# Unnormalised exponentials turned on VectorE and moved by DMA, in an attention and routed-expert layer

**Profile.** The page is one execution under the profiler, slowest core; times in us unless marked ns, Lnnn a source line. Parts: engine busy times, 40 slices in busy tenths (PEclk is TensorE's granted clock), DMA queues, the critical chain, the costliest instruction groups (busy, mean ns, idle before and its releaser), DMA issues. The chain is left out here.

```text
span 2395.2 us, 48585 instructions
## 1 busy us (share of the span) xinstructions
PE 2188.5 (91%) x16176; PEld 1471.6 (61%) x16176; DVE 1938.0 (81%) x4182; ACT 1105.3 (46%) x3105; POOL 903.1 (38%) x753
## 2 busy tenths in 40 slices
PE   5899999989999999999999999999999889179999
PEld 3566666656666666666666666666666544147666
DVE  4478778987998899789978987899888779877776
ACT  2455555545554555455545555555555477000000
POOL 1354444444544444445444444454444400000000
PEclk9899999999999999999999999999999999579999
DMA  4000000000000000000000000000000278035443
GB/s 107 1 2 2 1 6 4 2 4 6 4 2 5 8 2 1 5 8 2 1 4 8 2 2 4 8 2 2 4 8 1 87 272 305 25 109 143 138 136 95
DMA packets 54421, 91.21 MB, mean 38 GB/s; under 512 B 8416, under 2 KB 15328, under 8 KB 53920
## 3 DMA queue, kind: packets, MB, share of 16 engines
q1 hardware_dynamic: 35744, 54.52, 6.9%
q10 hardware_dynamic: 18432, 33.56, 4.8%
HBM read 47.17 MB, written 39.32 MB: 36 GB/s over the span
## 5 line engine op out<-in xcount | busy, mean ns | idle before, releaser
L448 POOL TENSOR_TENSOR prob<-prob,rec 128x768 f32<-128x768 f32 (+3 forms) x480 | 621.3, 1295 | 550.9 <-DVE rec L1489 550.8
L654 ACT ACTIVATE prob<-banks,nmax 128x384 f32<-128x384 f32 (+3 forms) x960 | 506.6, 534 | 429.3 <-DVE nmax L1480 427.7
L1480 DVE TENSOR_REDUCE nmax<-banks 128x2 f32<-128x768 f32 (+3 forms) x512 | 417.2, 815 | 101.2 <-PE banks L961 99.4
L975 PEld LDWEIGHTS banks<-cst,prob 128*128 128x128 f32 x2496 | 287.9, 143 | 185.1 <-issue 108.4
L975 PE MATMUL banks<-cst,prob 128*128 128x128 f32 x2496 | 362.6, 278 | 37.6 <-DVE pTe L1499 16.9
L959 PE MATMUL banks<-k3T,qT 128*128 128x128 f32 (+3 forms) x1024 | 390.0, 463 | 0.0
L959 PE MATMUL banks<-k1T,qT 128*128 128x128 f32 (+3 forms) x1024 | 373.2, 446 | 16.9 <-issue 16.7
L1499 DVE COPY pTo<-banks 128x512 f32<-128x512 f32 (+1 forms) x256 | 243.4, 951 | 73.6 <-PE banks L975 72.1
L454 POOL TENSOR_TENSOR qk<-ra,rb 128x512 f32<-128x512 f32 x128 | 173.8, 1358 | 276.9 <-DVE rb L1365 276.9
L961 PE MATMUL banks<-maskb,identb 128*128 128x128 bf16 x1024 | 225.1, 220 | 0.0
L959 PEld LDWEIGHTS banks<-k3T,qT 128*128 128x128 f32 x1024 | 155.7, 192 | 87.9 <-issue 71.2
(11 more groups left out here) (260 smaller groups left out, 3483.5 us busy)
## 6 DMA issues: line engine op xcount, KB each, us to landing
silu_dram<-pTo SPq DMA_DIRECT2D x128, 256.0 KB, 2.1
pTo<-silu_dram ACTq DMA_DIRECT2D x128, 256.0 KB, 2.6
x2dram<-attT SPq DMA_DIRECT2D x7, 256.0 KB, 2.0
x2nT<-x2dram SPq DMA_DIRECT2D x1, 1792.0 KB, 15.2
prob<-prob SPq DMA_DIRECT2D x48, 32.0 KB, 1.9
wide<-in_w_up SPq DMA_DIRECT2D x1, 1024.0 KB, 5.0
wide<-in_w_gt SPq DMA_DIRECT2D x1, 1024.0 KB, 7.3
out_x<-xn SPq DMA_DIRECT2D x4, 256.0 KB, 4.0
```

The lines of the kernel that those rows point to most:

```text
L448: pool.tensor_tensor(p, p, rec[:, u % 2].unsqueeze(2).to_broadcast([P, 2, span(u)]), ALU.mult)\
L654: ins = act.activation(probs(u)[:, a], score_tiles(u)[:, a], ACT.Exp, bias=nmax[:, u % 2, a:a + 1], accum_out=den[:, u % 2, a:a + 1])
L975: mm = pe.transpose(turn_tiles(u)[:, a, tile(kb)], probs(u)[:, a, tile(kb)], ident)
L1480: dve.tensor_reduce(nmax[:, u % 2], score_tiles(u), AX.X, ALU.max, negate=True).then_inc(maxed.sem, 1)
```

**Timings so far.**

- median of 3 runs: 2396.2 us
- profiled execution: 2397.41 us, its span 2395.2 us
- busy over the span: TensorE 2188.5 us (91%), VectorE 1938.0 (81%), ScalarE 1105.3 (46%), GpSimd 903.1 (38%)
- granted TensorE clock, mean: 0.966 of full speed
- DMA over the span: 91.21 MB, 38 GB/s; 1 to 8 GB/s during the attention, 109 to 143 GB/s in the expert tiles at the end, at most 305 GB/s in one of 40 slices, when spilled tiles and weights are loaded
- loads of the spilled 256 KB tiles: median 2.6 us from issue to landing

**Reference program.**

```python
x = x + attention(layernorm(x))     # 16 heads in 4 groups of 4; all f32
#   a1 = causal softmax(q k1^T / sqrt(96)) v1      shared rotary key
#   a2 = softmax(q ks^T / sqrt(96)) vs             32 selected tokens
#   a3 = causal softmax(q kw^T / sqrt(96)) vw      own key of each head
#   out = (g0 a1 + g1 a2 + g2 a3) @ w_proj
#   q, k1, ks, kw carry rotary embeddings on 64 of 96 features
x = x + experts(layernorm(x))
#   router softmax; per expert the tokens are sorted in groups of 64, the best
#   1024 groups of (group, expert) stay; fs = kept scores / (their sum + 1e-6)
#   h = silu(x Wup + bup) * (x Wgate + bgate) * fs ;  out = h Wdown + fs bdown
```

**Patch.** The exponentials stay unnormalised. VectorE transposes them in 32x32 blocks from SBUF to SBUF ("flip"), and for each query tile 16 transfers on the SyncE queue put the blocks into place, instead of TensorE's transposes and VectorE's copies out of PSUM. The value products go into a bank per query tile with a column block per branch. The reciprocals of the four heads' sums are made over 32 columns each, transposed by two TensorE transposes, copied out by ScalarE, and VectorE multiplies both branch sums by them; GpSimd adds the branches. For units of 384 and 512 keys the two branches' scores are handed over one bank at a time, each with a row maximum and a wait of its own. The rotary products move from VectorE to GpSimd. In the expert tiles the routing factors are stored to DRAM and spread over the hidden rows by one 256 KB broadcast load per tile, in a ring of four, in place of the bf16 matmul; the splitting into bf16 parts falls away. Slots of sorting passes, projections and router steps are moved to other units.

```diff
@@ -41,14 +41,16 @@
 BUDGET = NTOK // GROUP * TOPK
 HT = EXPERTS * HID // P
 EPT = P // HID
-SORT = 32
+FRING = 4
+SQ = 32
 NBLK = B // 2
 EPS_LN, EPS_RMS, EPS_DEN = 1e-5, 1e-6, 1e-6
 MASKED = -1e30
 N_P, N_S, N_T = 47, 2, 21
 NARROW = NU // 2
+NPIECE = NARROW + 2 * (NU - NARROW)
 RING = 8
-UP_BANKS = [0, 1, 2, 5]
+UP_BANKS = [0, 1, 2, 3]
...
         prob = sb("prob", [P, 3, 2, T])
         probx = sb("probx", [P, 2, P])
         nmax = sb("nmax", [P, 2, 2])
-        den = sb("den", [P, 2, 2])
-        rec = sb("rec", [P, 2, 2])
-        pTe = sb("pTe", [P, HPG, 2, (TT - 1) * P])
-        pTo = sb("pTo", [P, HPG, 2, TT * P])
-        attT = sb("attT", [P, T])
+        den = sb("den", [P, 2, HPG, 2])
+        rec = sb("rec", [P, 2, HPG, VD])
+        scaledT = sb("scaledT", [P, 2, P])
+        pTe = sb("pTe", [P, P // SQ, HPG * 2 * (TT - 1), SQ])
+        pTo = sb("pTo", [P, P // SQ, HPG * 2 * TT, SQ])
+        flipE = sb("flipE", [P, P // SQ, HPG * 2 * (TT - 1), SQ])
+        flipO = sb("flipO", [P, P // SQ, HPG * 2 * TT, SQ])
+        attT = sb("attT", [P, 2, T])
         ptok = sb("ptok", [P, TT, EXPERTS])
-        probT = sb("probT", [EXPERTS, T])
         parts = [sb(f"parts{i}", [P, T // 2]) for i in range(2)]
-        runs = [sb(f"runs{i}", [EXPERTS, T]) for i in range(2)]
+        kept = [sb(f"kept{i}", [P, T]) for i in range(2)]
+        runs, probT = [t[EXPERTS:P] for t in kept], kept[0][0:EXPERTS]
         x2dram = nc.dram_tensor("x2dram", (B, P, T), F32, kind="Internal").ap()
         score_dram = nc.dram_tensor("score_dram", (B, EXPERTS, T), F32, kind="Internal").ap()
         silu_dram = nc.dram_tensor("silu_dram", (NBLK, 2 * HT, P, T), F32, kind="Internal").ap()
+        f_dram = nc.dram_tensor("f_dram", (2, EXPERTS, HALF), F32, kind="Internal").ap()
         sorted_dram = nc.dram_tensor("sorted_dram", (B, EXPERTS, T), F32, kind="Internal").ap()
...
         def probs(u):
             if u == 3:
                 return probx[:]
-            return prob[:, u % 3 if u < 3 else (u - 4) % 3, :, 0:span(u)]
+            slot = u % 3 if u < 3 else (u - 4) % 3
+            return prob[:, slot].rearrange("p a c -> p (a c)")[:, 0:2 * span(u)].rearrange("p (a c) -> p a c", a=2)
+
+        def piece(u, a):
+
+            return u if u < NARROW else NARROW + 2 * (u - NARROW) + a
+
+        def values(qt):
+
+            return bank(4 if qt % 2 else 6)
...
         def score_tiles(u):
 
@@ -223,15 +237,13 @@
                 return bank(s).rearrange("p (a c) -> p a c", a=2)[:, :, 0:span(u)]
             return banks[:, s:s + 2, 0:span(u)]
 
-        def turn_tiles(u):
-
-            if u < NARROW:
-                return bank(4 + u % 2).rearrange("p (a c) -> p a c", a=2)[:, :, 0:span(u)]
-            return banks[:, 4:6, 0:span(u)]
+        def flipped_tile(qt):
+
+            return (flipO if qt % 2 else flipE)[:, :, 0:HPG * 2 * (qt + 1)]
 
         def turned_tile(qt):
-            return pTo if qt % 2 else pTe
-
+
+            return (pTo if qt % 2 else pTe)[:, :, 0:HPG * 2 * (qt + 1)]
...
+            def move(it, qt):
+
+                sp.wait_ge(flipped.sem, flipped.at(it, (qt + 1) * HPG))
+                for i in range(P // SQ):
+                    for j in range(P // SQ):
+                        sp.dma_start(turned_tile(qt)[j * SQ:(j + 1) * SQ, i], flipped_tile(qt)[i * SQ:(i + 1) * SQ, j])\
+                            .then_inc(moved[qt].sem, 16)
+
...
+            def spread(jj, n):
+
+                half, m = divmod(n, HT)
+                sp.wait_ge(h_ready.sem, h_ready.at(jj, n + 1 - FRING))
+                rows = f_dram[half, m * EPT:(m + 1) * EPT, bass.ds(jj * T, T)]
+                sp.dma_start(f_slot(n), rows.unsqueeze(1).to_broadcast([EPT, HID, T]))\
+                    .then_inc(f_back[n % FRING].sem, 16)
+
...
-            def normalise(it, u):
-                pool.wait_ge(rec_ready.sem, rec_ready.at(it, u + 1))
-                p = probs(u)
-                pool.tensor_tensor(p, p, rec[:, u % 2].unsqueeze(2).to_broadcast([P, 2, span(u)]), ALU.mult)\
-                    .then_inc(normed.sem, 1)
-
+            def rope(src, cosine, sine, a, b_):
+
+                H = ROPE // 2
+                pool.tensor_tensor(a, src, cosine, ALU.mult)
+                pool.tensor_tensor(b_[..., 0:H], src[..., H:ROPE], sine[..., 0:H], ALU.mult)
+                return pool.tensor_tensor(b_[..., H:ROPE], src[..., 0:H], sine[..., H:ROPE], ALU.mult)
+
+            def table(name):
+                return K(name).rearrange("p (t c) -> p t c", t=TT)
+
+            def rope_heads(S, t):
+                pool.wait_ge(act_k.sem, act_k.at(S, t + 1))
+                if t > 0:
+                    pool.wait_ge(rope_sum.sem, rope_sum.at(S, t))
+                else:
+                    pool.wait_ge(ks_sum.sem, ks_sum.at(S - 1, 1))
+                cs = table("ropeC")[:, t:t + 1].to_broadcast([P, 2 * HPG, ROPE])
+                sn = table("ropeS")[:, t:t + 1].to_broadcast([P, 2 * HPG, ROPE])
+                rope(qk[:, t % 2, :, KVL:KVL + ROPE], cs, sn, ra[:], rb[:]).then_inc(rope_ab.sem, 1)
 
             def sum_heads(S, t):
                 pool.wait_ge(rope_ab.sem, rope_ab.at(S, t + 1))
                 pool.tensor_tensor(qk[:, t % 2, :, KVL:KVL + ROPE], ra[:], rb[:], ALU.add).then_inc(rope_sum.sem, 1)
+
+            def rope_selected(S):
+                pool.wait_ge(act_sel.sem, act_sel.at(S, 1))
+                pool.wait_ge(rope_sum.sem, rope_sum.at(S, TT))
+                cs = table("ropeC")[0:KEEP, 0:1].to_broadcast([KEEP, HPG, ROPE])
+                sn = table("ropeS")[0:KEEP, 0:1].to_broadcast([KEEP, HPG, ROPE])
+                rope(ksraw[:, :, 0:ROPE], cs, sn, ra[0:KEEP, 0:HPG], rb[0:KEEP, 0:HPG]).then_inc(ks_ab.sem, 1)
 
             def sum_selected(S):
                 pool.wait_ge(ks_ab.sem, ks_ab.at(S, 1))
                 pool.tensor_tensor(kstok[0:KEEP, :, KVL:KVL + ROPE], ra[0:KEEP, 0:HPG], rb[0:KEEP, 0:HPG], ALU.add)\
                     .then_inc(ks_sum.sem, 1)
+
+            def add_branches(it, par, qt):
+
+                rows = attT[:, par, qt * P:(qt + 1) * P]
+                pool.wait_ge(selv_ready.sem, selv_ready.at(it, 1))
+                pool.wait_ge(scaled.sem, scaled.at(it, qt + 1))
+                pool.tensor_tensor(rows, rows, scaledT[:, 0], ALU.add).then_inc(half_added.sem, 1)
+                pool.wait_ge(half_added.sem, half_added.at(it, qt + 1))
+                pool.tensor_tensor(rows, rows, scaledT[:, 1], ALU.add).then_inc(att_ready.sem, 1)
 
...
@@ -645,26 +728,41 @@
 
 
             def exponentials(it, u, first):
-                act.wait_ge(maxed.sem, maxed.at(it, u + 1))
+                qt, h = divmod(u, HPG)
                 if u >= 3:
-                    act.wait_ge(turned.sem, turned.at(it, u - 2))
+                    act.wait_ge(flipped.sem, flipped.at(it, u - 2))
                 elif not first:
-                    act.wait_ge(turned.sem, turned.at(it - 1, NU + u - 2))
+                    act.wait_ge(flipped.sem, flipped.at(it - 1, NU + u - 2))
+                if h == 0 and qt >= 2:
+                    act.wait_ge(rec_ready.sem, rec_ready.at(it, qt - 1))
+                elif h == 0 and not first:
+                    act.wait_ge(rec_ready.sem, rec_ready.at(it - 1, qt + 3))
                 for a in range(2):
+                    act.wait_ge(maxed.sem, maxed.at(it, piece(u, a) + 1))
                     ins = act.activation(probs(u)[:, a], score_tiles(u)[:, a], ACT.Exp,
-                                         bias=nmax[:, u % 2, a:a + 1], accum_out=den[:, u % 2, a:a + 1])
-                ins.then_inc(weighed.sem, 1)
-
-            def att_out(it, tb=None):
-                act.wait_ge(summed.sem, summed.at(it, TT))
+                                         bias=nmax[:, u % 2, a:a + 1], accum_out=den[:, qt % 2, h, a:a + 1])
+                    if a == 1 or u >= NARROW:
+                        ins.then_inc(weighed.sem, 1)
+
+            def rec_out(it, qt):
+                act.wait_ge(rec_spread.sem, rec_spread.at(it, qt + 1))
+                if not (isinstance(it, int) and it == 0 and qt == 0):
+                    act.wait_ge(att_ready.sem, att_ready.at(it, qt))
+                act.activation(scaledT[:].rearrange("p a c -> p (a c)"), values(qt)[:, 2 * P:], ACT.Copy)\
+                    .then_inc(rec_back.sem, 1)
+
...
@@ -950,56 +1053,58 @@
                     pe.wait_ge(act_tk.sem, act_tk.at(it, TT))
                     if g == 0:
                         pe.wait_ge(k1T_ready.sem, k1T_ready.at(b, 1))
-                if u >= 2:
-                    pe.wait_ge(weighed.sem, weighed.at(it, u - 1))
-                elif not first:
-                    pe.wait_ge(weighed.sem, weighed.at(it - 1, NU + u - 1))
                 out_ = score_tiles(u)
                 for a, keys in ((0, k1T), (1, k3T[:, par, h])):
+                    if a == 0 or u >= NARROW + 2:
+                        if u >= 2:
```

(197 more changed lines are left out.)

325 lines of the change are left out of this document (161 added, 164 removed).

**Outcome.** The edit cost 10.8% of the run time.

The changed kernel takes 2655.2 us (median of 4 runs, 2651.38 to 2661.13) against 2397.9 us (median of 4 runs of the kernel before): a ratio of 1.1076, 95% interval 1.1049 to 1.1104. The profiled execution took 2661.13 us, its span is 2659.3 us.

What follows compares the result with a forecast made beforehand. TensorE and VectorE were to bound the attention, level at 45 us a group, 50 with unevenness: 269 us gained, perhaps 15 in the expert tiles, some microseconds lost at the attention's end; sum about 2120, predicted 2130 us, range 2050 to 2270.

Steps and rivals of the forecast that it cites:

- 269 us gained in the attention: Attention: 50 us a group expected instead of 58.4, 8.4 us less, times 32 groups.
- a little in the expert tiles: Expert tiles: spreading matmul (34.3 us for 90 tiles) goes; doubled reads at about 250 GB/s leave perhaps 15 us gain.
- The prediction's fear: Expert tiles: broadcast loads slow them by 40 us, part of the about 2490 us case; slower had chance 0.06.
- Split row maxima, wider reciprocals and the scaling: Attention, VectorE: together add about 4 us a group, against 2.5 us of small reciprocals removed.
- The average over a group: Attention: TensorE and VectorE level at 45 us a group; 50 expected because sorting makes VectorE uneven between groups.
- TensorE's work at the old clock: Attention: 55.4 us a group loses 11.4 of transposes, regains 1.2 for eight small ones, leaving 45.3.
- The flip at the copy's price: Attention, VectorE: a flip costs what the copy it replaces did, 1.22 us for 1024 columns.
- the moves, 5.2 MB a group, off the path: Attention: moves need some 105 GB/s, below the 305 GB/s the kernel reaches elsewhere.
- GpSimd light enough for the rotary work: Attention: GpSimd loses normalising, gains rotary work, stays near 27 us a group at 1365 ns for 512 columns.
- The prediction's rival: Attention: moves or GpSimd rotary chains (some 17 us) too late for TensorE, 60 us a group; slower had chance 0.06.

**Why the prediction was wrong.**

The prediction said 2130 us, by 269 us gained in the attention and a little in the expert tiles. It came out 257 us slower than before instead of 268 faster.

**Main cause.** The new loads of the routing factors keep only four of the sixteen DMA engines busy. The load's outer dimension is the 4 experts of a tile, and with nothing else moving the DMA share was 0.25 at 92 GB/s. A tile takes 3.5 us (446.7 us for 128) instead of 2.1, which is 175 of the 264 us by which the span grew. With each load issued as four loads of 32 partitions, same bytes and same rows, the kernel took 2502.3 instead of 2655.2 us, and the share rose to 0.91. The Trainium skill says this in "DMA: Bandwidth & Descriptors", section "Rules for kernel authors": an outermost dimension smaller than 16 confines a transfer to at most that many engines. The shares of 0.25 and 0.91 agree.

**The step that failed there.** The prediction priced the load by bytes: the doubled reads of a tile, some 250 GB/s, were to leave a gain of perhaps 15 us for 128 tiles. The shape of the load was not priced. The rate was 92 GB/s for the loads alone, 154 with the reloads of the spilled tiles. Even when spread, the loads are not free: the DMA share was 0.91 at 227 GB/s, and the expert tiles stayed 24 us longer than before. The prediction's fear, that these loads would slow the expert tiles by 40 us, was of the right kind and a quarter of the size.

**The second cause: the attention lost 82 us instead of gaining 269.** Three steps of the sum failed.

- *The price of the wide reciprocals.* "Split row maxima, wider reciprocals and the scaling" were to add 4 us a group. The reciprocals alone cost 7.0: 919 ns for 128 columns, eight a group. The trace before had the price, in these rows of VectorE's reciprocals by shape:

```profile
L1489 DVE RECIPROCAL rec<-den 128x2 f32<-128x2 f32 x512 | 80.7, 158 | 46.5 <-ACT prob L654 26.6 <-issue 9.9 <-ACT probx L654 6.7
L1471 DVE RECIPROCAL n<-n 128x16 f32<-128x16 f32 x32 | 8.1, 253 | 1.1
```

  From 2 to 16 columns is 95 ns, 6.8 ns a column: 128 columns are about 1 us, several times a product's or a copy's price. With reciprocals over 8 columns (195 ns) in their place the kernel took 2598.9 us, 56 us less.

- *The average over a group.* The prediction took the total of a group, 45 us for TensorE and for VectorE alike, and added 5 us for stalls. But a group has a half of narrow units (128 and 256 keys), with more work for TensorE, and a half of wide units (384 and 512 keys), now with more for VectorE, and with two score buffers neither engine can run far ahead from one into the other (so the kernel reads; no run changed the buffers). Averaged over 24 groups, the rotary products left the narrow half, where VectorE now idles (busy 19.7 of 27.4 us, before 25.1 of 29.5); TensorE, with less to transpose but the value products of the larger query tiles, was busy 25.9 us of it. The wide half got the reciprocals, the scaling and most sorting passes: VectorE went from 24.9 to 32.2 us and the half from 28.9 to 34.5. So 2.1 us were won and 5.6 lost. With the small reciprocals, 2.7 us less of VectorE's work in each half shortened the wide one by 2.1 us and the narrow one by 0.2.

  Even the two halves are an average. With the rotary products of queries and window keys back on VectorE, the narrow halves of a batch's first two groups took 1.1 us more for 5.5 us more of its work, those of the last two 5.0 and 5.5 us more for 5.5 and 6.6. So TensorE paces the first two only. That is why moving ten sorting passes of a batch out of the wide halves won nothing (2659.9 us): the wide halves got 9.9 us shorter, but the narrow half of the fourth group, which took the passes, grew by 11.7 us for 12.2 us more of VectorE's work.

- *TensorE's work at the old clock.* It was forecast at 45 us a group, the old work less the transposes, and showed 51.6. Its granted clock averaged 0.90 over the steady stretch, a mixture of its levels of 2.4 and 1.2 GHz, where it had been 0.99; in the wide half of a batch's fourth group, where it was busy 25.7 of 39.3 us, it was 0.81. The same score products over 512 keys took 680 ns on average instead of 606, before and after:

```profile
L959 PE MATMUL banks<-k1T,qT 128*128 128x512 f32 x152 | 79.7, 606 | 0.0
L1065 PE MATMUL banks<-k1T,qT 128*128 128x512 f32 x144 | 85.8, 680 | 34.2 <-ACT prob L742 34.0
```

  What the lower clock cost the time by itself was not isolated.

**What was right.** The flip at the copy's price (1235 against 1218 ns); the moves, 5.2 MB a group, off the path (VectorE's flips waited 1.4 us for them in 1110 us, and in the four groups of one batch they had landed 2.3 us or more before the value products that read them); GpSimd light enough for the rotary work. The prediction's rival, that its chains come too late, does not explain the loss: with the products of queries and window keys back on VectorE the kernel took 2694.4 us, 39 us more. A group did take more than the 60 us that this rival gave it (61.7), but for other reasons.

**What stays open.** With the loads split by expert row and the small reciprocals together the kernel takes 2452.7 us, still 54 more than before the change. In that kernel VectorE is busy 29.5 of 32.4 us in the wide half, and 24.9 of 28.9 before the change; how the rest divides among the scaling, the divided maxima and the moved sorting passes was not isolated, nor which of the hand-overs cost time by itself. One of them is new in the changed kernel: VectorE waits 0.8 us a group in the wide half for ScalarE's copy of the selected keys (14.6 us in 18 groups). No run put TensorE's transposes back, so what the flip and the moves are worth alone is not known.

**What to carry to other kernels.**

Before a load replaces a matmul, look at how many DMA engines its shape can use: price it by the share and rate of a transfer of the same outer dimension, not by the kernel's peak rate. When work is taken off one engine, cut the period where the pacing engine changes and sum each piece by itself: here the wide half took 7.3 us more of VectorE's work and 5.6 us more time. Idle time of an engine is not yet slack: a half in which VectorE idled 6.9 us grew by 11.7 us when 12.2 us of work came in, so try it before counting on it. An operation that is dear by the column, as the reciprocal is here, is done on the few distinct values, and the result is spread afterwards.

**What the runs showed of the hardware.**

- A reciprocal on VectorE took 158, 195, 253 and 919 ns for 2, 8, 16 and 128 columns, about 6 ns a column; a 32x32 block transpose from SBUF to SBUF 432 ns for 256 columns and 1235 for 1024, about 1 ns a column.
- Loads in which all the rows written come from four rows of 2 KB moved 23 GB/s per busy DMA engine when four were busy, and 15.6 when nearly all sixteen were, there beside the reloads of spilled tiles. The weights and spilled tiles, in a slice at 306 GB/s and a share of 0.81, got about 24. Whether the shared rows slow the engines was not separated.
- Sorting passes, products of two SBUF operands, took 281 ns on average when GpSimd was idle and 528 when it worked during more than half of them (128 x 128 elements, 24 groups of the changed kernel). The block transposes were alike in both cases (968 ns for 768 columns). The Trainium skill has it in "SBUF — State Buffer", section "Who interferes with whom": an instruction of VectorE with two SBUF inputs contends with a GpSimd instruction that reads SBUF, and one with a single SBUF input, outside the two-port modes, does not. Both agree here.
